# First pass of a three-pass graph kernel: 16 chunks of rows fetched singly by SyncE in place of 9

### What does this kernel compute?

```python
def _gat(x, src, dst, W, att_src, att_dst, bias, n):      # called twice
    xw = (x @ W).reshape(n, H, D)
    a_src = jnp.einsum('nhc,hc->nh', xw, att_src)
    a_dst = jnp.einsum('nhc,hc->nh', xw, att_dst)
    logits = jax.nn.leaky_relu(a_src[src] + a_dst[dst], NEG_SLOPE)
    m = jax.ops.segment_max(logits, dst, num_segments=n)
    ex = jnp.exp(logits - m[dst])
    s = jax.ops.segment_sum(ex, dst, num_segments=n)
    alpha = ex / (s[dst] + EPS)
    msg = xw[src] * alpha[..., None]
    return jax.ops.segment_sum(msg, dst, num_segments=n).mean(axis=1) + bias
...
    ef = jnp.concatenate([features[src], features[dst]], axis=-1)   # third pass
    att = jax.nn.relu(ef @ W_lin.T + b_lin)
    mx = jax.ops.segment_max(att, dst, num_segments=n_nodes)
    ex = jnp.exp(att - mx[dst])
    den = jax.ops.segment_sum(ex, dst, num_segments=n_nodes)
    alpha = ex / den[dst]
    new_features = jax.ops.segment_sum(alpha * ef, dst, num_segments=n_nodes)
```

### Which lines change?

The first pass fetches 16 chunks aside instead of 9: all 12 of unit 117 and the first four of unit 118. It does so in four loops of four turns: 32 edges of each chunk in one loop, four chunks a turn, so 128 rows a turn (21 or 22 a unit) in 16 turns instead of 64 in 18. The last two turns carry no rows. GpSimd issues seven indirect DMAs fewer in this pass. The other two passes stay as they are; their sources are loaded as before, and the count that SyncE waits for is written in another way.

```diff
     SIDE = NU - 14
-    SIDES, SIDE_W = (9, 9, 9), (71, 71, 131)
-    SIDE_LOOPS, SIDE_TURNS = (2, 2, 2), (9, 9, 9)
+    SIDES, SIDE_W = (16, 9, 9), (71, 71, 131)
+    SIDE_LOOPS, SIDE_TURNS = (4, 2, 2), (4, 9, 9)
     SIDE_ROOM = max(n * (HALF if p < 2 else 131) for p, n in enumerate(SIDES))
...
+    plan = list(zip(SIDES, SIDE_LOOPS, SIDE_TURNS))
+    SIDE_LOADS = (1 if SIDES[0] else 0, 1 if SIDES[1] and plan[1] != plan[0] else 0, RUNS if SIDES[2] else 0)
...
-                    if p == 2 and SIDES[2] and c.below(5) and c.at_least(4):
-                        fetch_side_sources(2)
-                    if SIDES[p] and p != 1 and c.below(RING) and c.at_least(RING - 1):
-                        sp.wait_ge(dst_aside_in, 96 + 16 if p == 0 else 96 + 16 + 16 * RUNS)
+                    if p > 0 and SIDE_LOADS[p] and c.below(5) and c.at_least(4):
+                        fetch_side_sources(p)
+                    if SIDE_LOADS[p] and c.below(RING) and c.at_least(RING - 1):
+                        sp.wait_ge(dst_aside_in, 96 + 16 * sum(SIDE_LOADS[0:p + 1]))
```

### What does the profiler show before the change?

One profiled execution on the slowest core, in us unless ns is written; L12 is line 12 of the kernel. 1 busy time (PEld: TensorE's weight loads), 2 busy tenths in 40 slices (PEclk: granted clock), 3 DMA queues, 4 the chain that ended last, 5 costly groups with the idle time before them and its releaser, 6 DMA issues.

```text
span 7902.0 us, 97542 instructions
## 1 busy us (share of the span) xinstructions
PE 3909.8 (49%) x22163; PEld 3616.5 (46%) x22163; DVE 3702.4 (47%) x9534; ACT 2935.8 (37%) x5708; POOL 4418.0 (56%) x4674
## 2 busy tenths in 40 slices
PE   4534444344445344444444444454666555655556
PEld 3434443333335343434333334454666555555556
DVE  3333333333334333333333333445776666666667
ACT  2222222222223233333333333453555444544445
POOL 4655655555555555555555555545666555555553
PEclk6566566655656555555555555565555555555555
DMA  5222222222222122222222222222222222222221
GB/s 119 61 48 49 49 49 49 52 48 48 49 47 48 44 50 49 49 46 48 48 46 49 48 50 45 50 56 60 76 72 70 68 68 68 68 69 69 68 66 51
DMA packets 336399, 448.34 MB, mean 57 GB/s; under 512 B 144450, under 2 KB 237834, under 8 KB 335460
## 3 DMA queue, kind: packets, MB, share of 16 engines
q0 software_dynamic: 149248, 216.55, 13.9%
q10 hardware_dynamic: 25824, 132.87, 5.5%
q1 hardware_dynamic: 160964, 95.57, 4.8%
HBM read 408.56 MB, written 40.09 MB: 57 GB/s over the span
## 4 chain that ended last, share of the span: by engine, by line
SPq 46%; issue 35%; DVE 8%; another core or an unknown queue 7%; ACT 2%; PE 1%; DMA 0%; DVEq 0%; POOLq 0%; ACTq 0%
SPq L1098 22%; SPq L1092 7%; SPq L1054 4%; SPq L1069 3%; SPq L1049 2%; SPq L1038 1%; SPq L1138 1%; DVE most L1468 1%; DVE psum L1463 1%; SPq L1051 1%; SPq L1071 1%; SPq L1066 1%; SPq L1060 1%; SPq L1042 1%
## 5 line engine op out<-in xcount | busy, mean ns | idle before, releaser
L1212 POOL DMA_INDIRECT rows<-tab,idx_now x4614 | 4368.7, 947 | 3391.4 <-issue 1373.1
L1463 DVE TENSOR_TENSOR_SCAN psum<-cut,psum 48x224 f32<-48x224 bf16 (+3 forms) x524 | 450.2, 882 | 1979.2 <-issue 783.3
L2347 PE MATMUL psum<-share,rows 128*65 128x76 f32 (+10 forms) x6204 | 1175.7, 378 | 52.0 <-issue 51.4
L2474 PE MATMUL psum<-own,hot_t 112*128 112x64 f32 x3126 | 694.0, 419 | 931.0 <-issue 610.7
L2347 PEld LDWEIGHTS psum<-share,rows 128*65 128x65 f32 x6204 | 1075.0, 221 | 74.8 <-issue 67.9
L2474 PEld LDWEIGHTS psum<-own,hot_t 112*128 112x128 f32 x3126 | 671.7, 328 | 955.4 <-issue 914.9
L2328 PE MATMUL psum<-ident,most 48*128 48x48 f32 (+1 forms) x524 | 171.4, 424 | 1603.8 <-issue 1071.8
L2328 PEld LDWEIGHTS psum<-ident,most 48*128 48x128 f32 (+1 forms) x524 | 129.4, 306 | 1648.1 <-issue 1098.2
L1991 ACT ACTIVATE psum<-logit 128x48 f32<-128x48 f32 (+1 forms) x262 | 56.0, 214 | 1773.2 <-DVE logit L1493 1466.1
L2490 PE MATMUL psum<-hot,prob 128*128 128x112 f32 x3120 | 662.3, 405 | 6.4 <-DVE prob L1732 4.6
L2490 PEld LDWEIGHTS psum<-hot,prob 128*128 128x128 f32 x3120 | 643.6, 317 | 7.2 <-DVE prob L1732 4.8
(11 more groups left out here) (287 smaller groups left out, 6129.8 us busy)
## 6 DMA issues: line engine op xcount, KB each, us to landing
rel_t<-rel_row ACTq DMA_DIRECT2D x128, 672.0 KB
rows<-tab,idx_now POOLq DMA_INDIRECT x4614
rel_t<-rel_runs ACTq DMA_DIRECT2D x64, 672.0 KB
side_room<-tab SPq DMA_DIRECT2D x2304, 0.3 KB
side_room<-tab SPq DMA_DIRECT2D x1152, 0.5 KB
own<-tab SPq DMA_DIRECT2D x262, 63.0 KB
cut<-cut_row SPq DMA_DIRECT2D x130, 120.2 KB
tab<-row SPq DMA_DIRECT2D x130, 112.0 KB
```

What stands on the lines that cost most here:

```text
L1212: nc.gpsimd.indirect_dma_start(rows_of[p][:, G * c.s + j, 0:D] if raw else rows_of[p][:, G * c.s + j, :], None, x if raw else halves[p], b ...
L1463: done = nc.vector.tensor_tensor_scan(running, cuts[:, 0:-1], values, NEG, ALU.add, ALU.max)
L2347: done = nc.tensor.matmul(summed[:, :, LO[j]:HI[j]], chunk_rows(p, c, j)[:, 0:D + 1], of[:, j, :, 0:SUBS[j]], start=not opened, stop=j == ...
L2474: done = nc.tensor.matmul(added3[:, j, :], hot_t[k][:, P * j:P * j + P], own3[c.s][:, 0:D], start=True, stop=True)
```

### What were the times without the change?

| what | value |
| --- | --- |
| time, median of 3 runs | 7916.35 us (7915.89 to 7948.94) |
| the profiled execution's own time | 7903.94 us |
| its span | 7902.0 us |
| TensorE busy (matmul) | 3909.8 us, 49% |
| VectorE busy | 3702.4 us, 47% |
| ScalarE busy | 2935.8 us, 37% |
| GpSimd busy | 4418.0 us, 56% |
| software queue of the indirect DMAs | 149248 packets, 216.55 MB |
| chain that ended last: SyncE's instructions | 46%, of which line 1098 22%, line 1092 7% |
| chain that ended last: issue | 35% |

### What was expected?

The prediction took SyncE's instruction issue to bound the first pass's loops. About 9 us more in each of 96 units gives 864 us; 7916 + 864 - 25 = 8755 us, range 8600 to 8950 us.

### Faster or slower?

Run time went up by 7.2%.

The changed kernel takes 8506.65 us (median of 10 runs, 8478.95 to 8530.28), the kernel before 7931.41 us beside it. The ratio is 1.072, 95% interval 1.0699 to 1.0742, which on 7931.41 us is 554 to 589 us slower.

What follows compares the result with a forecast made beforehand.

Steps and rivals of the forecast that it cites:

- the direction: Whole kernel: slower by over 0.5%, chance 0.98; within 0.5% 0.01, faster by over 0.5% 0.01.
- What bounds the loops: First-pass loops: SyncE's instruction issue is the limit, in series with its cut fetch, for which later vector work waits.
- The strongest way to a time that is not slower: First-pass loops: SyncE's rows fit into waiting time, leaving only 25 us of relief, 7891 us; within 0.5% had chance 0.01.
- The relief: First pass: 12 units without rows save 16 us, seven fewer indirect DMAs save 9 us; 25 us back.
- The price of a further row: First-pass loops, SyncE: 10.7 more rows at 0.62 us each add 6.6 us a unit.
- The loading of numbers: First-pass loops, SyncE: loading about twice as many node numbers adds between 1.2 and 2.4 us a unit.
- The 0.8 us a unit for a longer loop body: First-pass loops, SyncE: the loop body grows, adding about 0.8 us; single instructions already take up to 0.7 us without waiting.
- the three terms: First-pass loops: further rows, number loading and longer loop body together add about 9 us a unit, 864 us on 96 units.

### Why the direction was right and the size too large

**The main cause, as measured.** The changed kernel is 1.072 times as long as the kernel before (1.0699 to 1.0742, 554 to 589 us) because SyncE, which already set the pace in the loops of the first pass, must issue 21.3 instead of 10.7 single-row DMAs in each of 96 units, all in series with the cut fetch for which VectorE waits. A unit there went from 19.26 to 25.43 us, which is 592 us on 96 units. Fetching every row twice in the kernel before, with the numbers loaded once, made it 1.0611 times as long, 4.75 us a unit or 0.45 us for each further row. Loading 22 numbers instead of 10 or 11, with the rows left alone, made it 1.008 times as long, 0.75 us a unit. Together that is 5.5 of the 6.2 us a unit; to which part the remaining 0.7 us belongs is not known.

**What bounds the loops: right.** The forecast named SyncE's issue as the limit and put the vector work behind the cut. In the same 1800 us of trace VectorE waited 422.3 us for the cut before the change and 984.4 us after it, and no computing engine was busier.

**The strongest way to a time that is not slower: refuted.** It held that the rows would fit into time in which SyncE waits. In the trace of neither kernel does SyncE show a wait between 400 and 2300 us, and the loops grew by 592 us.

**The relief: right in kind, its size not settled.** The forecast gave 25 us back, for two turns without rows and seven gathers fewer. With the new loops but only 8 chunks, at the old rate of rows, the kernel took 0.9962 times as long (0.994 to 0.9985), 12 to 48 us less, where the same reckoning gives 15 us. In the changed kernel units 102 to 117 took 14.9 us less: 3.2 us in the 12 units of the turns without rows, for which the forecast had 16 us, and 11.7 us in the three behind them. The run with 8 chunks also shows that four loops and the second pass's own source load cost nothing visible.

**The price of a further row: wrong, the main miss.** The forecast took 0.62 us, the mean of a row over two units of the trace, for 10.7 more rows, 6.6 us a unit. With every row fetched twice in the kernel before, as many further rows cost 4.75 us. That is 178 of the 272 us by which the loops were forecast too long. That the miss was not larger is luck: over 1000 us of the same trace the mean row took 0.79 us, which would have made the term about 8.4 us. A mean over a unit mixes two paces. While GpSimd's gathers run, a row takes SyncE 0.65 to 1 us on average and more; otherwise it takes 0.46 us. The burst of twelve gathers does not get longer when SyncE gets more to do; it lasts about 15 us in a unit of 19 as in a unit of 25. So all that is added to a unit runs in the quiet part, at the quick pace, and instructions that used to be slow move into it. That is why the rows' own time grew by 8.2 us a unit (8.3 to 16.5 us), more than was forecast, while the other instructions of the same unit shrank from 9.0 to 5.5 us, which the forecast took as fixed. A unit is better read as SyncE's work at its quick pace plus a loss for each gather. With seven and three gathers a unit instead of twelve, and SyncE's work unchanged, the unit fell from 25.43 to 21.26 and 18.28 us, 0.75 to 0.83 us for each gather. Drawn on in a straight line from twelve and three, an estimate, twelve cost 9.5 us; that leaves 15.9 us of quick work after the change, and 9.7 us before it if the loss is the same there.

**The loading of numbers: the size was off.** The forecast said 1.2 to 2.4 us a unit. With 22 numbers loaded instead of 10 or 11 and the rows left alone, the load instruction's median did grow by 2.2 us (2.43 to 4.63 us), but the unit by 0.75 us. An instruction's own length was taken for its price in the unit, the same fault as with the rows. In the changed kernel itself this price was not measured apart: if all of the 0.7 us that is left over belonged to it, it would be 1.45 us, inside the forecast.

**The 0.8 us a unit for a longer loop body: not borne out.** It was put on because single SyncE instructions took up to 0.7 us without a wait. Those stretches come with GpSimd's gathers and are gone outside them: with the changed kernel's loop body and three gathers a unit, 21 rows were issued in 11.03 us, at a median of 0.46 us outside the burst. If the three terms are set to 4.75, 0.75 and 0 and the 0.7 us left over is added, 96 units cost 595 us, and the sum is 7931 + 595 - 25 = 8501 us, beside 8507 measured. This closes the sum but does not test it, since the 0.7 us was itself taken from the measured unit.

**What about a gather slows SyncE** is open in part. It is not the number of bytes: with 32 rows a gather instead of 128 the bandwidth fell from 38 to 22 GB/s, the number of packets on its queue stayed at 149024, and the unit grew to 27.7 us. Whether it is GpSimd's writing of descriptors or the packets in the DMA engines was not separated. The slow pace begins some 1.5 us after the first gather's start and lasts beyond the last one's end, and so do the packets of the gathers' queue: at the median the first starts 1.6 us after the first gather, and the last ends 15.9, 9.7 and 4.7 us after it with twelve, seven and three gathers, where the slow pace ends near 16.5, 9 and 4.5 us. This speaks for the packets, but was only read and not tested. The Trainium skill, page "DMA: Bandwidth & Descriptors", section "SWDGE vs HWDGE vs iDMA", says that GpSimd's and SyncE's DMAs feed different queues inside each of the same DMA engines, which take turns between them. A meeting place of that kind fits with what is seen here; no run here shows that it is the one.

### What carries over to other kernels?

When one engine sets the pace, price added work by its marginal cost and not by the mean of its present instructions: if part of its time is slow because another engine disturbs it for a fixed stretch of each unit, added work can run at the undisturbed pace, as it did here. To find that pace, sort instructions of one kind by the phase of the other engine's bursts before multiplying. And relieving GpSimd by single-row DMAs from another queue makes sense only while that queue has time to spare: here 7 gathers of 1.24 us were bought with 896 further row DMAs and a higher rate in the loops, at 575 us.

### What did the runs show of the hardware that was not expected?

- Indirect DMAs of GpSimd slow the instruction stream of SyncE: the three instructions of one row (two on registers and the DMA) take 0.46 us without them and 0.65 to 1 us on average, at times 2 us, with them. Each gather of 128 rows of 288 bytes cost SyncE 0.75 to 0.83 us in a unit.
- A gather of 32 rows took GpSimd 0.86 us instead of 0.94 us, used as many packets as one of 128, and slowed SyncE more: a row 0.94 us on average instead of 0.77 us.
- Loading 22 values into SyncE's registers with one instruction took 4.63 us at the median, loading 10 or 11 took 2.43 us.
